# Values of a perceiver's last cross-attention projected key-major and partly in earlier stages, queries one group ahead, one activation table set

## What was changed

L3x gets a function of its own, `normed_cross_attention`. Its values are projected key-major, context tile by context tile, for four groups at a time, and written to a tensor in device memory, from which each group loads its own (with the split done by ScalarE and GpSimd). The values of groups 0 to 3 are made in plain float32 in L0a (8 tiles), L0f (1), L1x (3), L1a (2) and L1f (2), those of groups 4 to 7 in three passes at the start of L3x. A group's queries are projected, normed and split in the group before, the output projection stands behind the key projection, and every key chunk has its root, norm and split by itself. All square roots become a logarithm and an exponential, and one table set is loaded at the start. Also changed, and not shown: loads of the weights by part, buffer names and places, and the same root in the other stages.

```diff
         steps.then(dve.bn_stats(self.stats[:], core.x[:]))
-        steps.then(dve.bn_aggr(self.mean_var[:], self.stats[:]))
-        dve.tensor_scalar(veps, self.mean_var[:, 1:2], 1e-5, None, ALU.add).then_inc(self.var_ready, 1)
-        dve.wait_ge(self.std_ready, 1)
-        steps.then(dve.reciprocal(rstd, std))
-        dve.tensor_scalar(self.xn[:], core.x[:], self.mean_var[:, 0:1], rstd, ALU.subtract,
+        dve.bn_aggr(self.mean_var[:], self.stats[:]).then_inc(self.var_ready, 1)
+        dve.wait_ge(self.rstd_ready, 1)
...
-        act.activation(self.small[:, 1:2], self.small[:, 0:1], ACT.Sqrt).then_inc(self.std_ready, 1)
+        act.activation(self.small[:, 0:1], self.mean_var[:, 1:2], ACT.Ln,
+                       bias=self.core.eps5[:]).then_inc(self.log_ready, 1)
+        act.wait_ge(self.log_ready, 1)
+        act.activation(self.small[:, 1:2], self.small[:, 0:1], ACT.Exp, scale=-0.5).then_inc(self.rstd_ready, 1)
...
+class ContextValues:
+    EARLY = KT
+    TILES_OF = {"L0a": range(0, 8), "L0f": range(8, 9), "L1x": range(9, 12), "L1a": range(12, 14),
+                "L1f": range(14, 16)}
...
+    def tensor(self, pe, i, bank, part=0, parts=1):
+        if part == 0:
+            if i == 0:
+                pe.wait_ge(self.w_in, 16)
+            if i >= 2:
+                pe.wait_ge(self.kept, i - 1)
+        for c in range(part * CT // parts, (part + 1) * CT // parts):
+            mm = pe.matmul(bank[:], self.core.ctx_t[:, c, i * P:(i + 1) * P], self.w[:, c, :], start=(c == 0),
+                           stop=(c == CT - 1))
+        if part == parts - 1:
+            mm.then_inc(self.filled, 1)
+    def scalar(self, act, i, bank):
+        act.wait_ge(self.filled, i + 1)
+        if i >= 2:
+            act.wait_ge(self.stored[i % 2], i // 2 * 16)
+        act.activation(self.tile[:, i % 2, :], bank[:], ACT.Copy).then_inc(self.kept, 1)
+    def store(self, sp, i):
+        sp.wait_ge(self.kept, i + 1)
+        sp.dma_start(self.place(i), self.tile[:, i % 2, :].rearrange("p (g d) -> p g d", g=HG)).then_inc(self.stored[i % 2], 16)
...
+def normed_cross_attention(core, name, wkq, wv, wo, mask, ctx_t, norm_cols):
...
+                for i in range(KT):
+                    sp.wait_ge(tile_kept, i + 1)
+                    sp.dma_start(values.place(KT + i),
+                                 v_tile[i % 2][:].rearrange("p (g d) -> p g d", g=HG)).then_inc(tile_stored[i % 2], 16)
+                for b in range(2):
+                    sp.wait_ge(tile_stored[b], KT // 2 * 16)
...
+                def project_values(kt):
+                    keys = slice(kt * P, (kt + 1) * P)
+                    if kt % 4 == 0:
+                        pe.wait_ge(ctx_kept, kt // 4 + 1)
+                    if kt >= 4:
+                        pe.wait_ge(tile_kept, kt - 3)
+                    for c in range(CT):
+                        mm = three_passes(ring_bank(kt)[:], (ctx_hi[:, c, keys], ctx_lo[:, c, keys]),
+                                          (wv_hi[:, c, :], wv_lo[:, c, :]), start=(c == 0), stop=(c == CT - 1))
+                    mm.then_inc(tile_filled, 1)
+                def project_q(g):
+                    pe.wait_ge(w_q_in, g * 16 + 16)
+                    for h in range(HG):
+                        for c in range(CT):
+                            mm = pe.matmul(q_bank[:, h * P:(h + 1) * P], w_q[:, c, h * HD:(h + 1) * HD],
+                                           core.xn_t[:, c, :], start=(c == 0), stop=(c == CT - 1))
+                    mm.then_inc(q_proj, 1)
...
+                    pe.wait_ge(w_kept, g + 1)
+                    if first:
+                        pe.wait_ge(tile_kept, KT)
+                    else:
+                        pe.wait_ge(p_ready, g * 16)
+                    for n in range(NC):
+                        for c in range(CT):
+                            mm = three_passes(ring_bank(n)[:], (w_hi[:, c, :], w_lo[:, c, :]),
+                                              (ctx_hi[:, c, chunk(n)], ctx_lo[:, c, chunk(n)]),
+                                              start=(c == 0), stop=(c == CT - 1))
+                        mm.then_inc(k_proj, 1)
+                        if n > 0:
+                            sum_squares(n - 1)
+                    if not first:
+                        project_out(g - 1, (0, 1))
+                    sum_squares(NC - 1)
+                    if not first:
+                        project_out(g - 1, (2, 3))
+                    pe.wait_ge(q_ready, g + 1)
+                    for h in range(HG):
+                        for c in range(NC):
+                            n = h * NC + c
+                            if h == 0:
+                                pe.wait_ge(k_ready, g * NC + c + 1)
+                            else:
+                                pe.wait_ge(s_read, g * 16 + n - 3)
+                            heads = slice(h * P, (h + 1) * P)
+                            three_passes(ring_bank(n)[:], (q_hi[:, heads], q_lo[:, heads]),
+                                         (k_hi[:, chunk(c)], k_lo[:, chunk(c)])).then_inc(s_ready, 1)
+                    if not last:
+                        project_q(g + 1)
...
+                    for kt in range(KT + AHEAD):
+                        if kt < KT:
+                            turn(kt)
+                        if kt == 5 and not last:
+                            sum_q_squares(g + 1)
+                        if kt == 12:
+                            pe.wait_ge(diag_ready, g * 2 + 2)
+                            pe.matmul(rinv_bank[:], core.ones_r[:], aux_hi[0][:], start=True, stop=False)
+                            pe.matmul(rinv_bank[:], core.ones_r[:], aux_lo[0][:], start=False,
+                                      stop=True).then_inc(rinv_ready, 1)
+                        if kt >= AHEAD:
+                            weigh(kt - AHEAD)
+                pe.wait_ge(wv_kept, 1)
+                for kt in range(KT):
+                    project_values(kt)
+                    if kt == 2:
+                        project_q(0)
+                    if kt == 5:
+                        sum_q_squares(0, used=False)
+                group(0, first=True)
...
+                    def square(n):
+                        act.wait_ge(k_proj, g * NC + n + 1)
+                        if n >= 2:
+                            act.wait_ge(sumsq_ready, g * NC + n - 1)
+                        act.activation(aux[:, n % 2, :], ring_bank(n)[:], ACT.Square, scale=float(HD ** -0.5))
+                        act.activation(aux_hi[n % 2][:], ring_bank(n)[:], ACT.Square,
+                                       scale=float(HD ** -0.5)).then_inc(squared, 1)
+                    def root(n):
+                        act.wait_ge(sumsq_ready, g * NC + n + 1)
+                        act.activation(rms[:, n, :], out_bank[:], ACT.Ln, bias=core.eps5[:]).then_inc(rms_read, 1)
+                        act.wait_ge(rms_read, g * NC + n + 1)
+                        act.activation(rms[:, n, :], rms[:, n, :], ACT.Exp, scale=-0.5).then_inc(rms_ready, 1)
+                    def keep_hi(n):
+                        act.wait_ge(raw_ready, g * NC + n + 1)
+                        act.activation(k_hi[:, chunk(n)], raw[:, n, :], ACT.Copy).then_inc(k_hi_kept, 1)
+                    square(0)
+                    square(1)
+                    root(0)
+                    square(2)
+                    root(1)
+                    keep_hi(0)
+                    square(3)
+                    root(2)
+                    keep_hi(1)
+                    root(3)
+                    keep_hi(2)
+                    keep_hi(3)
+                    act.wait_ge(v_in, g * 16 + 16)
+                    if not first:
+                        act.wait_ge(pv_done, g * 16)
+                    for n in range(4):
+                        at = slice(4 * n, 4 * n + 4)
+                        act.activation(v_hi[:, at, :], v_raw[:, at, :], ACT.Copy).then_inc(v_hi_kept, 1)
...
+                    weight(0)
+                    weight(1)
+                    normalize(0)
+                    weight(2)
+                    normalize(1)
+                    keep_lo(0)
+                    weight(3)
+                    normalize(2)
+                    keep_lo(1)
+                    normalize(3)
+                    keep_lo(2)
+                    keep_lo(3)
+                    dve.wait_ge(k_ready, g * NC + NC)
...
                     keys.tensor(pe, kt)
+                    if kt == 4:
+                        pe.wait_ge(qkv_biased, 3)
+                        values.tensor(pe, 0, tile_bank(0))
+                    if kt == 8:
+                        for i in (1, 2, 3):
+                            values.tensor(pe, i, tile_bank(i))
+                    if 11 <= kt <= 16:
+                        i = 4 + (kt - 11) // 2
+                        values.tensor(pe, i, tile_bank(i), part=(kt - 11) % 2, parts=2)
```

(92 more changed lines are left out.)

635 lines of the change are left out of this document (473 added, 162 removed).

## What the kernel has to compute

```python
xn  = layernorm(x)                                   # 128 x 512
q   = rms(xn  @ Wq.T, eps=1e-5) * q_norm_w           # 32 heads x 128 queries x 128
k   = rms(ctx @ Wk.T, eps=1e-5) * k_norm_w           # 8 groups x 2048 keys x 128
v   = ctx @ Wv.T                                     # 8 groups x 2048 keys x 128
p   = softmax(q @ k.T / sqrt(128) + mask)            # 4 heads share one group's k and v
x  += (p @ v).reshape(128, 4096) @ Wo.T
```

## Baseline

| | us |
|---|---|
| median of 3 runs (1752.21 to 1756.38) | 1755.44 |
| span of the profiled execution | 1752.0 |
| TensorE busy / weight loads | 1581.9 (90%) / 1199.3 |
| VectorE busy | 1074.7 (61%) |
| ScalarE busy | 922.2 (53%) |
| GpSimd busy | 283.8 (16%) |
| one ScalarE table load; 10 in the norms, 16 in L3x | 1.283 |
| TensorE's wait for a norm, at most stages | 3.2 to 3.3 |
| TensorE's waits for `L1a_kc` (L2330) and `L1x_s` (L1690) | 3.1 and 1.9 |
| ScalarE square / logarithm of 128x512 in L3x, mean of one | 0.598 / 0.691 |
| VectorE reciprocal of 128x1 | 0.153 |

### Profiler output for the unedited kernel

How to read it: one execution, slowest core, us unless ns; L and a number is a source line. 1 busy time by engine, 2 the same in 40 slices (tenths; PEclk the granted TensorE clock), 3 DMA queues, 4 the chain that set the end, 5 groups by cost and what they waited for, 6 DMA issues and landing times. The chain is left out here.

```text
span 1752.0 us, 23311 instructions
## 1 busy us (share of the span) xinstructions
PE 1581.9 (90%) x7553; PEld 1199.3 (68%) x7553; DVE 1074.7 (61%) x2216; ACT 922.2 (53%) x1592; POOL 283.8 (16%) x248
## 2 busy tenths in 40 slices
PE   4999999999989768797899978968999999999996
PEld 4788788878864333684666647847877877877863
DVE  5666666666667942574788836646476476476473
ACT  4554554555455411452388855536556556556552
POOL 0000000000003410342266634500000000000000
PEclk9999999999999879899999989979999999999997
DMA  7011010111064043451622115441100101101011
GB/s 260 15 40 57 24 60 36 33 51 38 22 240 161 0 165 99 156 166 72 153 30 32 21 70 159 137 180 37 37 24 36 60 24 37 58 24 42 18 55 76
DMA packets 32555, 131.65 MB, mean 75 GB/s; under 512 B 5184, under 2 KB 7360, under 8 KB 23792
## 3 DMA queue, kind: packets, MB, share of 16 engines
q1 hardware_dynamic: 32496, 130.94, 22.5%
HBM read 125.16 MB, written 0.26 MB: 72 GB/s over the span
## 5 line engine op out<-in xcount | busy, mean ns | idle before, releaser
L1878 POOL TENSOR_TENSOR L2x_p_lo<-L2x_e_t,L2x_p_hi 128x512 fp32r<-128x512 f32 x80 | 105.1, 1324 | 63.2 <-ACT L2x_p_hi L2063 62.5
L746 DVE TENSOR_TENSOR L0x_k_lo<-bank,L0x_k_hi 128x512 fp32r<-128x512 f32 x128 | 85.7, 688 | 42.5 <-ACT L0x_k_hi L635 42.0
L746 DVE TENSOR_TENSOR L3x_k_lo<-bank,L3x_k_hi 128x512 fp32r<-128x512 f32 x128 | 85.4, 688 | 40.0 <-ACT L3x_k_hi L635 39.9
L389 PE MATMUL bank<-L0x_ctx_hi,L0x_w_hi 128*128 128x512 f32 x256 | 103.7, 405 | 4.2 <-DVE L0x_ctx_lo L661 4.2
L389 PE MATMUL bank<-L3x_ctx_hi,L3x_w_hi 128*128 128x512 f32 x256 | 102.8, 401 | 4.2 <-DVE L3x_ctx_lo L661 4.2
L635 ACT ACTIVATE L0x_k_hi<-bank 128x512 fp32r<-128x512 f32 x128 | 74.2, 599 | 54.7 <-PE bank L511 54.7
L635 ACT ACTIVATE L3x_k_hi<-bank 128x512 fp32r<-128x512 f32 x128 | 73.9, 599 | 53.2 <-PE bank L511 53.2
L390 PE MATMUL bank<-L3x_ctx_lo,L3x_w_hi 128*128 128x512 f32 x256 | 101.2, 395 | 0.0
L391 PE MATMUL bank<-L3x_ctx_hi,L3x_w_lo 128*128 128x512 f32 x256 | 101.1, 395 | 0.0
L391 PE MATMUL bank<-L0x_ctx_hi,L0x_w_lo 128*128 128x512 f32 x256 | 101.0, 394 | 0.0
L390 PE MATMUL bank<-L0x_ctx_lo,L0x_w_hi 128*128 128x512 f32 x256 | 100.2, 391 | 0.0
(11 more groups left out here) (630 smaller groups left out, 4374.5 us busy)
## 6 DMA issues: line engine op xcount, KB each, us to landing
L0x_w_kqv<-in_L0x_kqv SPq DMA_DIRECT2D x7, 1536.0 KB, 6.3
L3x_w_kqv<-in_L3x_kqv SPq DMA_DIRECT2D x7, 1536.0 KB, 6.4
L0x_w_o<-in_L0x_o SPq DMA_DIRECT2D x8, 1024.0 KB, 4.9
L1a_w_o<-in_L1a_o SPq DMA_DIRECT2D x8, 1024.0 KB, 7.4
L2a_w_o<-in_L2a_o SPq DMA_DIRECT2D x8, 1024.0 KB, 7.4
L3x_w_o<-in_L3x_o SPq DMA_DIRECT2D x8, 1024.0 KB, 4.8
L0x_s<-in_ctx_t SPq DMA_DIRECT2D x4, 1024.0 KB, 12.7
L0a_w<-in_L0a_w SPq DMA_DIRECT2D x4, 1024.0 KB, 10.7
```

What stands on the lines that cost most here:

```text
L389: pe.matmul(out, left[0], right[0], start=start, stop=False)
L746: dve.tensor_tensor(p_lo[:, kt % 4, :], ring_bank(kt)[:], bits(p_hi[:, kt % 4, :]), ALU.subtract).then_inc(p_ready, 1)
L1878: pool.tensor_tensor(p_lo[:, t % 8, :], e_of(t), bits(p_hi[:, t % 8, :]), ALU.subtract).then_inc(low_pool, 1)
```

## Forecast, written ahead of the run

The prediction took TensorE to bound the last cross-attention. Its terms, -53 + 6 + 7 - 12 = -52 us, gave 1704 us, between 1684 and 1724 us, with 0.94 for faster by over 0.3%.

## Timing with the edit

Faster: a run takes 3.4% less time than it did.

| | before | after |
|---|---|---|
| median | 1753.93 us | 1695.74 us (1694.2 to 1698.92, 4 runs) |
| span of the profiled execution | 1752.0 us | 1692.4 us |
| mean granted TensorE clock of that execution | 0.962 | 0.979 |

After against before is 0.9664, 95% interval 0.9641 to 0.9687: 58 us less.

What follows compares the result with a forecast made beforehand.

Steps and rivals of the forecast that it cites:

- The loop of the last cross-attention: In L3x, value passes and transposes leave the groups: 12 us each, 96 us in eight, net -53 us.
- new waiting: In L3x's key chunks, ScalarE's 3.2 us against TensorE's 3.1 us: 0.6 us a group allowed.
- Ahead of the first output tile: At the start of L3x, 16 value tiles of 12 passes add 43 us, all on the path.
- move inside the group and cost the same: In L3x's groups, the queries' new place was claimed to leave their cost unchanged.
- The prediction's way to no gain: In L3x, ScalarE's roots per chunk delay scores 7 us a group, 1760 us; within 0.3% 0.03, slower 0.03.
- The holes of L0a: In L0a, eight float32 value tiles, 28 us, against TensorE's largest wait of 21.5 us: +6 us.
- The holes of the four stages behind it: In L0f, L1x, L1a and L1f, eight value tiles, 28 us, meet 21 us of waits: +7 us.
- The table loads: At about nine further norms and roots, loads of 1.28 us and reciprocals leave the chain: -12 us.

## Review

### Why the prediction was right, and where it was right by luck

The change took 58 us off where 52 us were forecast, 1695.7 us against 1704 us. The main cause is the last cross-attention (L3x): TensorE bounds it, and a group of its loop went from 65.4 to 51.5 us, 97 us in seven groups, for 38 us more ahead of the first output tile, 59 us net. Half of the value projection left this stage for idle time of TensorE elsewhere, and that alone is worth 43.5 us: with all 32 value tiles in the last cross-attention the kernel took 1739.2 us. No run puts the value projection back into the groups; that its removal is what a group gained rests on the count of passes below and on the waits. Point by point:

- **The loop of the last cross-attention**, forecast 12 us a group and 53 us net, measured 13.8 us a group and 59 us net. The mechanism is right, the sizes are off both ways. A projection's pass costs 0.23 us, where the prediction wrote 0.22 us (its products, 10.7 and 43 us, are a little above what 0.22 gives), and where 0.6 us a group of new waiting was allowed, the old wait of 1.0 us for the low part of the queries (7.2 us in seven groups) went away. Together, 48 x 0.23 + 16 x 0.12 + 1.0 = 14.0 us. Ahead of the first output tile the forecast comes to 43 - 12 = 31 us, and it was 37.6 us: a tile takes 2.79 us, 16 of them 44.7 us, and the second group's queries, 3.7 us, now stand there too. TensorE also sat idle for 5.3 us before the first tile, and with the first queries in that place the kernel took 1693.4 us against 1699.3 us beside it.
- **That the queries "move inside the group and cost the same".** TensorE's work is the same, but the place is not free. Without the value projection TensorE has little to do between the last key chunk and the scores, and between the last scores and their exponential. The output projection covers the first gap and the next group's queries the second. With the queries put back in their own group the kernel took 1726.2 us, with the output projection put back behind the scores 1714.7 us. The prediction's way to no gain, 1760 us, was that the roots per chunk hold back the scores. It is the other way round: with one root for all four key chunks TensorE waited 4.2 us a group for the keys and the kernel took 1746.8 us, and with the roots per chunk it waits for no key in these seven groups.
- **The holes of L0a** (TensorE's waits there, filled with value tiles), forecast +6 us for eight tiles: the stage grew by 6.4 us.
- **The holes of the four stages behind it**, forecast +7 us for eight tiles: L0f to L1f took 3.7 us less than before. This step failed. It set each tile's 3.5 us against the wait it stood in and left out the clock. Before, the granted clock was 0.66 to 0.83 in the windows of 20 us from 620 to 680 us and from 700 to 720 us, so matmuls there ran in part at the 1.2 GHz level; with the tiles it was 1.00 in all of them. The eight matmuls of the query projection in L1x took 5.95 us before and 3.70 us after. With the sixteen early tiles left out, about 55 us of TensorE's work, the low clocks were back and the kernel took 1697.3 us, which cannot be told from the kernel after; by the traces the sixteen tiles cost 3.7 us together, against 13 us forecast. Up to 3.1 us of the gain, in L1a, may be chance: that stage alone varied from 99.1 to 103.4 us with the same code. That the array is throttled unless it is kept active is what the Trainium skill says in "TensorE: Matmul & The Clock Gate", section "What's actually happening"; the granted clock in these windows agrees.
- **The table loads**, forecast -12 us from "about nine further norms and roots": this step failed too. The stretches without tiles changed by -0.5, -3.0 and +0.3 us, and the one of -3.0 us took 319.2 us in one trace of the kernel after and 322.9 us in another. A table load in a norm hardly stands on the chain. Before, at the first norm behind the last cross-attention:

```profile
1708.11 1.28 ACT L191 ACT_TABLE_LOAD   x1 [7.29 <-PEq L342]
1708.15 0.69 DVE L179 BATCH_NORM_STATS2 L3a_ln_stats<-x 128x6 f32<-128x512 f32 x1 [0.33 <-PEq L342]
...
1709.40 0.20 ACT L191 ACTIVATE L3a_ln_small<-L3a_ln_small 128x1 f32<-128x1 f32 x1
```

  The load runs beside the statistics and ends at 1709.39, 0.15 us after the variance is there. From the start of the statistics to the start of the normed rows (1709.84 before) it took 1.69 us before and 1.50 us after; over all twelve norms it was 1.57 to 1.70 us before and 1.51 us after, under 0.2 us each. Nor did the loads of the roots in L1x and L1a count: before and without the early tiles, with the loads gone, TensorE's longest waits there were the same to 0.2 us. What the single table set buys is elsewhere: with the square root back in the norms alone the kernel had 145 table loads in place of one and took 1818.7 us, because the logarithm and the exponential of every key chunk's root then had a load each. The Trainium skill, "ScalarE: Activation LUTs", section "Table sets: the hidden batching unit", has logarithm and exponential in one shared set; the trace agrees as long as no square root is left (1 load), but with the square roots in the norms it shows a load between the two (145 in all).

The two failed steps had opposite signs: 11 us too pessimistic on the holes, some 9 us too optimistic on the tables. That they nearly cancel is luck: with the tables alone put right the forecast would have been about 1713 us, 17 us too high.

### What to carry to other kernels

Where an idle stretch is followed by matmuls at a low clock, filling it can be worth more than its length: 55 us of work moved there from a bound stage cost 3.7 us here, and taking 7.7 us of it out won nothing. When a block of matmuls leaves a loop, ask which chains of other engines it covered, and put what is left of the independent work exactly behind those chains. Before a table load is counted, look at what runs beside it; and ask whether a function outside the shared table set is left: here the set was loaded once only in the kernels without a square root.

### What was not expected of the hardware

- A wait cost more than its length: with one root for all chunks TensorE waited 4.2 us a group and the group lost 6.5 us, with the clock at 0.70 in the 10 us behind the wait.
- With 7.7 us of the value tiles' matmuls in L0a left out, 2.6 us came through to the next projection, and that projection then took 6.1 instead of 3.7 us: the stage ended 0.1 us earlier.
- A square root in each norm, on one column of 128 numbers, changed the table loads of a whole program from 1 to 145; the same preload in the kernel before, with its square roots, removed none of 37.
